# Two-layer expert model: the last expert layer adds its gated rows into the output by an accumulating indirect scatter

## The diff under test

Ahead of the last routing SyncE copies `x_tok` into the output, which has 128 more rows at its end. The table of tokens by slot and row is widened by a table of the gates, so that each row of a slot has its weight, and a destination row; rows of a slot with no token have a destination among the 128 extra rows. Behind the bias, VectorE copies the slot's destinations and multiplies its rows by their weights. In place of the store GpSimd issues an indirect DMA that adds the 128 rows into the output; each waits until the one before it has landed. `combine` is gone, and with it `outs2`.

```diff
--- before.py
+++ after.py
@@ -298,7 +298,8 @@
 
             QUARTER = 2 * NT // 4
             place, place_i, place_slot = sb("place", [P, NT]), sb("place_i", [P, NT], I32), sb("place_slot", [P, NT])
-            in_row, in_slot = sb("in_row", [P, 2 * NT, P]), sb("in_slot", [P, 2 * NT, slots])
+            in_row, in_slot = sb("in_row", [P, 2 * NT, P]), sb("in_slot", [P, 2 * NT, 2 * slots])
+            pad_row = sb("pad_row", [P, slots])
             tk = ctx.enter_context(nc.psum_tensor(tag + "tk", [P, 512], F32))
             row_ready, table_done = (ctx.enter_context(nc.semaphore(tag + n)) for n in ("row_ready", "table_done"))
         counts_ready, both_ready, owner_ready, step_done = (
@@ -326,7 +327,7 @@
                 for q in range(2 * NT):
                     if q % QUARTER == 0:
                         pe.wait_ge(row_ready, q // QUARTER + 1)
-                    last = nc.tensor.matmul(tk[:, 0:slots], in_row[:, q, :], in_slot[:, q, :], start=(q == 0),
+                    last = nc.tensor.matmul(tk[:, 0:2 * slots], in_row[:, q, :], in_slot[:, q, :], start=(q == 0),
                                             stop=(q == 2 * NT - 1))
                 last.then_inc(table_done, 1)
 
@@ -398,10 +399,13 @@
                     link(nc.vector.tensor_scalar(place_i[:], place_i[:], 7, None, ALU.arith_shift_right))
                     link(nc.vector.tensor_copy(place_slot[:], place_i[:]))
                     link(nc.vector.scalar_tensor_tensor(place[:], place_slot[:], -float(P), picked[:], ALU.mult, ALU.add))
-                    link(nc.vector.tensor_tensor(in_slot[:, own, :], place_slot[:].unsqueeze(2).to_broadcast([P, NT, slots]),
+                    number, weight = in_slot[:, own, 0:slots], in_slot[:, own, slots:2 * slots]
+                    link(nc.vector.tensor_tensor(number, place_slot[:].unsqueeze(2).to_broadcast([P, NT, slots]),
                                                  t["slot_no"][:, 0:slots, 0].unsqueeze(1).to_broadcast([P, NT, slots]),
                                                  ALU.is_equal))
-                    link(nc.vector.tensor_tensor(in_slot[:, own, :], in_slot[:, own, :],
+                    link(nc.vector.tensor_tensor(weight, number,
+                                                 t["b_gate"][:, k, :].unsqueeze(2).to_broadcast([P, NT, slots]), ALU.mult))
+                    link(nc.vector.tensor_tensor(number, number,
                                                  t["token_no"][:].unsqueeze(2).to_broadcast([P, NT, slots]), ALU.mult))
                     for q in range(2):
                         part = slice(q * QUARTER, (q + 1) * QUARTER)
@@ -412,9 +416,14 @@
                         last.then_inc(row_ready, 1)
                         dve.wait_ge(row_ready, 2 * k + q + 1)
             if tag == "b_":
+                nc.vector.memset(t["b_dest"][:], 0)
                 link(nc.vector.memset(t["b_token"][:], 0))
                 dve.wait_ge(table_done, 1)
-                link(nc.vector.tensor_copy(t["b_token"][:, 0:slots], tk[:, 0:slots]))
+                nc.vector.tensor_scalar(t["b_token"][:, 0:slots], tk[:, 0:slots], -1.0, 0.0, ALU.add, ALU.max)
+                nc.vector.tensor_copy(t["b_weight"][:], tk[:, slots:2 * slots])
+                link(nc.vector.tensor_scalar(pad_row[:], tk[:, 0:slots], 0.0, t["pad_no"][:, 0:1], ALU.is_equal, ALU.mult))
+                link(nc.vector.scalar_tensor_tensor(t["b_dest"][:, 0:slots], tk[:, 0:slots], -1.0, pad_row[:], ALU.add,
+                                                    ALU.add))
 
 
 def slot_buffers(nc, ctx, tag, RING, hidden, biased):
@@ -479,6 +488,8 @@
         if gathered:
             token_ready, token_seen = sem("token_ready"), sem("token_seen")
             token = [sb(f"token{b}", [P, 1], U32) for b in range(RING)]
+            dest = [sb(f"dest{b}", [P, 1], U32) for b in range(RING)]
+            scaled, sum_seen = sem("scaled"), sem("sum_seen")
         loads = 4 if b1 is not None else 2
         block = ctx.enter_context(nc.Block())
         whole, rest = slots // RING, slots % RING
@@ -597,6 +608,10 @@
                     ins = nc.vector.tensor_tensor(yo[b][:], yp[b % 2][:, 0:D], bb[b][:], ALU.add)
                 ins.then_inc(freed[b], 1)
                 if gathered:
+                    nc.vector.tensor_copy(dest[b][:], t["b_dest"][:, bass.ds(s, 1)])
+                    dve.wait_ge(freed[b], (0 if use is None else use) + 2)
+                    nc.vector.tensor_scalar(yo[b][:], yo[b][:], t["b_weight"][:, bass.ds(s, 1)], None,
+                                            ALU.mult).then_inc(scaled, 1)
                     dve.wait_ge(rows_in[b], 16 * (0 if use is None else use) + 16)
                     list_tokens(s + RING, b)
 
@@ -628,6 +643,15 @@
                 pool.wait_ge(freed[b], 1 + use + 1)
                 pool.dma_start(outs[bass.ds(s, 1), :, :].rearrange("s p c -> (s p) c"), yo[b][:]).then_inc(stored[b], 16)
 
+            def add_rows(s, b, before, count):
+
+                pool.wait_ge(scaled, s + 1)
+                if before is not None:
+                    pool.wait_ge(stored[before], 16 * count)
+                pool.sem_inc(sum_seen, 1)
+                pool.indirect_dma_start(outs, bass.IndirectOffsetOnAxis(dest[b][:, 0:1], 0), yo[b][:], None,
+                                        compute_op=ALU.add).then_inc(stored[b], 16)
+
             def gather(s, b):
                 pool.wait_ge(token_ready, s + 1)
                 pool.sem_inc(token_seen, 1)
@@ -638,62 +662,22 @@
                 for s in range(RING):
                     gather(s, s)
                 ahead = slots - RING
-                with pool.Fori(0, ahead // RING) as i:
+                pool.wait_ge(t["out_begun"], 16)
+                for s in range(RING):
+                    add_rows(s, s, s - 1 if s else None, 1)
+                    gather(s + RING, s)
+                with pool.Fori(1, ahead // RING) as i:
                     for j in range(RING):
-                        store(i * RING + j, j, i)
+                        add_rows(i * RING + j, j, (j - 1) % RING, i + (1 if j else 0))
                         gather(i * RING + j + RING, j)
                 for s in range(ahead // RING * RING, slots):
-                    store(s, s % RING, s // RING)
+                    add_rows(s, s % RING, (s - 1) % RING, (s - 1) // RING + 1)
                     if s + RING < slots:
                         gather(s + RING, s % RING)
             else:
                 each_slot(pool, store)
             for b in range(RING):
                 pool.wait_ge(stored[b], 16 * (whole + (b < rest)))
-
-
-def combine(nc, t, tag, base, outs, finish):
...
-        @block.gpsimd
-        def _(pool):
-            for tt in range(NT):
-                if tt >= GB:
-                    pool.wait_ge(res_ready, tt - GB + 1)
-                for k in range(2):
-                    pool.indirect_dma_start(gb[tt % GB][:, k, :], None, outs,
-                                            bass.IndirectOffsetOnAxis(row[:, k, tt:tt + 1], 0)).then_inc(got[tt % GB], 16)
-
...
 
 
 def mix_and_project(nc, d, t):
@@ -1528,6 +1512,7 @@
         @block.sync
         def _(sp):
 
+            sp.dma_start(d["out_tiles"], t["x_tok"][:]).then_inc(t["out_begun"], 16)
             for g in range(NG):
                 sp.wait_ge(h_ready, g + 1)
                 sp.dma_start(d["tokens2"].rearrange("(t p) c -> p t c", p=P)[:, g * GT:(g + 1) * GT, :],
@@ -1665,7 +1650,9 @@
                            allow_small_or_imprecise_dtypes=True)
             nc.gpsimd.iota(t["slot_no"][:], [[1, S2], [0, E2]], base=0, channel_multiplier=0,
                            allow_small_or_imprecise_dtypes=True)
-            nc.gpsimd.iota(t["token_no"][:], [[P, NT]], base=0, channel_multiplier=1,
+            nc.gpsimd.iota(t["token_no"][:], [[P, NT]], base=1, channel_multiplier=1,
+                           allow_small_or_imprecise_dtypes=True)
+            nc.gpsimd.iota(t["pad_no"][:], [[0, 1]], base=N + 1, channel_multiplier=1,
                            allow_small_or_imprecise_dtypes=True)
             nc.gpsimd.iota(t["row_no"][:], [[1, P]], base=0, channel_multiplier=0,
                            allow_small_or_imprecise_dtypes=True)
@@ -1694,10 +1681,9 @@
         rows1 = nc.dram_tensor("rows1", [S1, P, D], F32, kind="Internal").ap()
         outs1 = nc.dram_tensor("outs1", [S1, P, D], F32, kind="Internal").ap()
         tokens2 = nc.dram_tensor("tokens2", [N, D], F32, kind="Internal").ap()
-        outs2 = nc.dram_tensor("outs2", [S2, P, D], F32, kind="Internal").ap()
         flat = lambda a: a.rearrange("s p c -> (s p) c")
         d["rows1"], d["outs1"], d["tokens2"] = flat(rows1), flat(outs1), tokens2
-        out_tiles = out.rearrange("b (t p) c -> p (b t) c", p=P)
+        d["out_tiles"] = out[0:N, :].rearrange("(t p) c -> p t c", p=P)
         t = {
             "used": [],
 
@@ -1710,6 +1696,8 @@
```

(9 more changed lines are left out.)

## The program it belongs to

```python
def _L0_ffn_ref(tensor, Wr, br, W1, b1, W2, b2):
    logits = jnp.einsum('bsd,de->bse', tensor, Wr) + br
    probs = jax.nn.softmax(logits, axis=-1)
    topv, topi = jax.lax.top_k(probs, NUM_SELECTED)
    gate = jnp.sum(jax.nn.one_hot(topi, NUM_BANKS, dtype=tensor.dtype) * topv[..., None], axis=-2)
    h = jax.nn.relu(jnp.einsum('bsd,edh->bseh', tensor, W1) + b1)
    y = jnp.einsum('bseh,ehm->bsem', h, W2) + b2
    out = jnp.einsum('bse,bsem->bsm', gate, y)
    return out
x = x + _L0_attn_ref(...)
x = x + _L0_ffn_ref(_L0_cond2_ref(cond_1024, x, ...), Wr, br, W1, b1, W2, b2)
```

## The kernel as it stood

| what | before |
|---|---|
| time, median of 3 runs | 1098.1 us (1096.98 to 1101.82) |
| the profiled execution's own time | 1096.79 us |
| its span | 1095.1 us |
| TensorE busy | 837.3 us (76%) |
| VectorE busy | 426.8 us (39%) |
| GpSimd busy | 348.7 us (32%) |
| software DMA queue (GpSimd's) | 11280 packets, 30.04 MB, 8.5% of 16 engines |
| hardware DMA queue (SyncE's) | 61632 packets, 145.76 MB, 37.5% of 16 engines |

### One profiled run, no edit

One profiled execution on the slowest core, in us unless ns is written; L12 is line 12 of the kernel. 1 busy time (PEld: TensorE's weight loads), 2 busy tenths in 40 slices (PEclk: granted clock), 3 DMA queues, 4 the chain that ended last, 5 costly groups with the idle time before them and its releaser, 6 DMA issues. The chain is left out here.

```text
span 1095.1 us, 15270 instructions
## 1 busy us (share of the span) xinstructions
PE 837.3 (76%) x4705; PEld 697.4 (64%) x4705; DVE 426.8 (39%) x1101; ACT 292.8 (27%) x797; POOL 348.7 (32%) x426
## 2 busy tenths in 40 slices
PE   6499899924989466667766764799999999999900
PEld 6356598812434255566656654799999999999800
DVE  0532334326662588887887138011111111111123
ACT  2011022100213444444444320133322332233200
POOL 1273022256663174444441000112221122212146
PEclk9999989966889768877788785799999999999955
DMA  8350079931110100000000015499999999999424
GB/s 277 115 189 29 23 253 355 343 101 34 39 38 1 40 1 1 1 0 0 0 0 1 20 58 200 152 352 345 342 337 345 348 338 347 342 340 350 147 86 144
DMA packets 72944, 176.17 MB, mean 161 GB/s; under 512 B 18142, under 2 KB 43056, under 8 KB 60880
## 3 DMA queue, kind: packets, MB, share of 16 engines
q1 hardware_dynamic: 61632, 145.76, 37.5%
q0 software_dynamic: 11280, 30.04, 8.5%
HBM read 150.98 MB, written 24.77 MB: 160 GB/s over the span
## 5 line engine op out<-in xcount | busy, mean ns | idle before, releaser
L536 PEld LDWEIGHTS b_hp<-b_xT,b_wa 128*128 128x128 f32 x1504 | 178.0, 194 | 4.1 <-issue 1.8
L536 PE MATMUL b_hp<-b_xT,b_wa 128*128 128x128 f32 x1504 | 178.5, 278 | 1.2 <-DVE b_xT L588 1.2
L576 ACT ACTIVATE b_hT<-b_hp,b_ba 128x128 f32<-128x128 f32 x376 | 102.3, 383 | 281.6 <-PE b_hp L536 281.6
L545 PE MATMUL b_yp<-b_wb,b_hT 128*128 128x256 f32 x752 | 169.9, 379 | 0.0
L545 PEld LDWEIGHTS b_yp<-b_wb,b_hT 128*128 128x128 f32 x752 | 139.3, 190 | 17.0
L1091 PE MATMUL pa<-rp,kq 128*128 128x128 f32 x384 | 68.5, 341 | 56.4 <-ACT rp L1191 51.0
L629 POOL DMA_DIRECT2D outs<-b_yo x47 | 27.4, 584 | 263.1 <-DVE b_yo L597 247.3
L1091 PEld LDWEIGHTS pa<-rp,kq 128*128 128x128 f32 x384 | 61.8, 246 | 61.4 <-issue 49.4
L634 POOL DMA_INDIRECT b_xr<-tokens,b_token x47 | 45.7, 972 | 120.5 <-DVE b_token L605 106.5
L588 DVE COPY b_xT<-b_tp 128x256 f32<-128x256 f32 x47 | 20.0, 425 | 160.5 <-PE b_tp L525 160.5
L597 DVE TENSOR_TENSOR b_yo<-b_yp,b_bb 128x256 f32<-128x256 f32 x47 | 20.0, 425 | 146.8 <-PE b_yp L545 146.8
(11 more groups left out here) (267 smaller groups left out, 1303.6 us busy)
## 6 DMA issues: line engine op xcount, KB each, us to landing
b_wa<-in_W SPq DMA_DIRECT2D x47, 1024.0 KB
b_wb<-in_W SPq DMA_DIRECT2D x47, 1024.0 KB
a_wa<-in_W1e SPq DMA_DIRECT2D x39, 256.0 KB, 3.7
a_wb<-in_W2e SPq DMA_DIRECT2D x39, 256.0 KB, 4.5
b_bb<-in_b SPq DMA_DIRECT2D x47, 128.0 KB
outs<-b_yo POOLq DMA_DIRECT2D x47, 128.0 KB, 5.7
rows<-zero SPq DMA_DIRECT2D x1, 4992.0 KB, 22.0
a_xr<-rows SPq DMA_DIRECT2D x39, 128.0 KB, 4.1
```

Source lines behind the costliest of these rows:

```text
L536: last = nc.tensor.matmul(hp[b % 2][:, c // 4, c % 4, :], wa[b][:, k, c * P:(c + 1) * P], xT[b][:, k, :], start=(k == 0), stop=(k == KC - 1))
L545: last = nc.tensor.matmul(yp[b % 2][:, 0:D], hT[b][:, c, :], wb[b][:, c, :], start=(c == 0), stop=(c == C - 1))
L576: last = nc.scalar.activation(hT[b][:, c, :], hp[b % 2][:, c // 4, c % 4, :], ACT.Relu, bias=ba[b][:, c:c + 1])
```

## Timing with the edit

New time over old: 0.9841, so faster.

| what | before | after |
|---|---|---|
| time, median of 4 runs | 1099.96 us (1096.98 to 1103.14) | 1082.38 us (1080.67 to 1084.86) |
| ratio | | 0.9841, 95% interval 0.9803 to 0.988 |
| span of the profiled execution | 1095.1 us | 1078.8 us |
| first result of the last expert layer (VectorE's bias addition) | 708.45 us | 713.30 us |
| last result | 1038.12 us | 1066.92 us |

The kernel is 17.6 us faster. Between the two profiled spans 16.3 us went: 45.1 us were won at the end, 24.0 us given back in the slots, and 4.85 us ahead of the first result.

What follows compares the result with a forecast made beforehand. TensorE was taken to set the pace of the last expert stage, 7.25 us a slot, with DMA engines at nine tenths too. 1098 - 48 (end) + 3 (routing) + 23 (slots) = 1076, called 1075 us, range 1048 to 1125.

Steps and rivals of the forecast that it cites:

- The slots: Last expert stage: each slot takes 7.75 us, 0.5 us more over 46 slots, 23 us given back.
- two mechanisms: Slots: late gathers (1.1 us, then 1 to 2 more) lose their slack; serial scatters need 7.4 to 8.9 us.
- The reading of the target: In each accumulating scatter of the slots: reading its target adds 1 to 2.5 us to the chain.
- The end: Behind the last store: 56 us go, a scaling, last scatter and landing of some 8 us come; gain 48 us.
- Routing and start: Ahead of the first gather: two more multiplies of 0.94 us or more and short operations, 3 us given back.
- The copy of x into the output: Sent while the queues are nearly idle; claimed to cost nothing.
- The strongest way to the other side: Under weight loads an accumulating scatter lands after 9 us, the chain sets 9 us a slot; about 1133 us; slower 0.27.

## Looking back

### Why the prediction was right, and which of its terms were off

**The main cause.** The change removes a serial stage at the end and lengthens each slot. The final combine cost 57.0 us from the last result to the end; with the accumulating scatter 11.9 us are left, a gain of 45.1 us. The 46 slots took 7.69 us each instead of 7.17, which gives 24.0 us back, since each scatter waits for the landing of the one before and holds back the gather queued behind it; 4.85 us came ahead of the first result. That makes 16.3 us between the two spans, and 17.6 us between the medians (1099.96 to 1082.38 us). The forecast was 1075 us, range 1048 to 1125, faster.

**The slots, forecast 0.5 us more each and 23 us in all: measured 0.52 and 24.0 us, the size partly by luck.** The forecast named two mechanisms, and both are there. First, the scatters form a row: each waits for the landing of the one before (7.0 us in the median) and starts 0.8 us after it, more than the 7.25 us that TensorE needs. Second, the gather of the slot four ahead stands behind the scatter on GpSimd, and had only 1.5 us to spare. The forecast took them side by side; in the trace the first feeds the second. The gather starts 6.0 us after its slot's result instead of 2.0, mainly as the scatter ahead of it waits, where the forecast had 1.1 us more. It then lands within 5.5 us in the median instead of 7.0, where the forecast had 1 to 2 us more than 7.0. Together that makes it 2.5 us later, against a forecast of 2.1 to 3.1: two errors that cancel.

By the times, undoing either mechanism alone gives back next to nothing. With the gather put ahead of the scatter the kernel took 1078.4 us. With the row of scatters split over two targets (the odd slots' rows then go to a second tensor and are missing from the output) it took 1077.7 us. With both edits, the odd slots missing again, it took 1059.4 us, TensorE waited for no gather, and the slots took 7.27 us. With two targets alone the second mechanism acts as it was forecast, without the serial wait: the gather starts 1.7 us later than before, and the one that TensorE waits for at 911.0 us lands after 8.3 us. With the gather first alone it is less clear that the row is too long by itself: in the one traced execution TensorE ran at its full pace for the first 30 slots and the row kept up with it, at 7.24 us a scatter from 778.02 to 922.89 us, until landings of 8.7 and 9.8 us made the gathers late again.

The Trainium skill, "DMA: Bandwidth & Descriptors", section "Rules for kernel authors", says that an accumulating DMA reads its destination and writes it later with nothing that holds the bytes between, and asks to wait for the earlier one's semaphore; that is the reason for the serial wait. No run here left it out on a shared target, so the loss it guards against was not seen.

**The reading of the target, forecast as 1 to 2.5 us of landing: not seen under the weight loads, where the price is the issue.** With a plain indirect scatter in place of the adding one, the wait kept, the kernel took 1061.8 us, so the adding does cost the slots their pace. But the landing, which is counted from the start of GpSimd's instruction, fell only from 7.0 to 6.5 us, and that is the shorter issue (997 instead of 1582 ns); behind the issue it was 5.4 us with the adding and 5.5 us without. Only at the end, with few loads beside it, was the adding one longer there, some 2.2 against 1.4 us. The row came out near the forecast because 5.7 us for the plain store, 1.0 us more issue (1.58 against 0.58) and 0.8 us between landing and start make 7.5 of the measured 7.8 us, where the forecast had 5.7, 0.4 and 0.3 and let the reading fill the rest. The adding also sends 96 more packets a slot through the queue in which the gather follows. The Trainium skill, "DMA: Bandwidth & Descriptors", section "SWDGE vs HWDGE vs iDMA", says that an engine drains such a ring packet by packet and takes turns among its queues. No run here separates the packets from the longer issue, and the gathers' landings do not settle it: behind an adding scatter one took 8.3 us with two targets, but their median was 5.5 us in the kernel after.

**The end, forecast a gain of 48 us: 45.1.** The forecast put a scaling, the last scatter and its landing there, 8 us in all. The last result came at 1066.92 us and the last scatter had landed at about 1073.4, 6.5 us later, though it could start only at 1069.70, behind the landing of the scatter before at 1068.92: with few loads beside it, the landing took only 3.7 us. What the forecast left out is what comes behind the landing, 5.3 us, of which 4.79 are a drain of GpSimd. In the kernel before that drain ended at 1092.9 us, ahead of the kernel's end at 1095.1, and cost nothing that shows. What it waits for is not known.

**Routing and start, forecast 3 us: 4.85 us.** The routing itself, from its first reduction to the first gather, grew from 37.86 to 40.40 us, 2.5 us, near the forecast; from there to the first result it took 1.2 us less. The other 3.5 us stood ahead of it: 1.0 us before the first matmul of the conditioning, and 2.5 us in its matmuls, whose clock rose later (16 matmuls 6.49 us instead of 5.24, the last group 3.19 instead of 1.96). The copy of x into the output, for which the forecast put nothing, flew there. Of the five profiled executions with the copy four had these groups slow (6.36 to 6.63 and 3.05 to 3.29 us), and one, with two targets, had them at 5.23 and 1.96 us. With a single trace without the copy, this neither shows nor rules out that the copy delays the clock.

**The strongest way to the other side, a landing of 9 us that sets 9 us a slot: seen in part.** With both edits, when two scatters are under way, the landings had a median of 9.3 us. With the gather first alone two single scatters took 8.7 and 9.8 us. But in the kernel after the median was 7.0 us, beside weight loads that had become slower themselves (320 instead of 343 GB/s in all). That the second eased the first is plausible and was not tried.

**What stays open.** With the gather put first alone, one execution took 1068.6 us and four took 1076.8 to 1081.2; only the fastest has a trace. Whether the others fell into late gathers sooner, and what makes a few landings long, was not found.

### What to carry to other kernels

Folding a final pass into a pipelined stage wins the pass, and costs what it adds to the period of the stage: take each loop that a DMA closes (landing, plus the time to the next start) and compare it with the compute of one slot; here 7.0 + 0.8 us against 7.25. Look also at what an in-order issuing engine has queued behind the new wait: a gather with 1.5 us to spare was the second loop. Here undoing one of the two loops gave next to nothing, and only both together gave the time back. Look last at what an engine still has to do at the end of its program once no other work hides it.

### What the runs showed of the hardware

- An indirect scatter of 128 rows of 1 KB that adds cost GpSimd 1582 ns of issue, and one that writes 997 ns; it sent 96 more packets (14256 against 9744 in the whole queue, over 47 scatters), though bytes and HBM traffic are counted the same (25.84 MB in the queue, 146.79 MB read from HBM in both). If the plain store and the writing scatter have equally many, the 32 gathers of the combine took 48 packets each (11280 less 9744); by an estimate from these counts the writing scatter has 48 and the adding one 144.
- Under weight loads at some 320 to 340 GB/s its landing, issue included, was 7.0 us in a row of single ones and 9.3 us with two under way; less the issue it was 5.4 us, and 5.5 us for the writing one. The last four of a run, with few loads beside them, took 3.7 to 3.9 us, and 2.4 us for the writing one: there, less the issue, the adding one is some 0.8 us longer.
- From the landing of one scatter to the start of the next, which waited for it, 0.8 us passed.
- A drain at the end of GpSimd's program took 4.8 us behind the last adding scatter, and 7.7 us in the run with the writing one.
